# Negated row maxima of one softmax as three bf16 terms in place of two fp32r terms

## The edit

The negated maxima are written as three bf16 terms instead of two fp32r ones. `negpad`, `negT` and `ones` become bf16. VectorE executes four small operations per tile (round to bf16, rest, round the rest, last rest), each waiting for the one ahead of it, where it executed two. `turn_neg` is a product with a bf16 copy of the identity (`ident16`, made by VectorE ahead of the first loads' use) instead of a float32 transpose, and `subtract_max` reads three rows instead of two. The order of work on every engine is otherwise as it was.

```diff
@@ -191,9 +191,10 @@
         keep = sb("keep", [P, T])
         neg_half = sb("neg_half", [P, T])
         rneg = sb("rneg", [P, T, HALVES, ROWTILES, EO])
-        negpad = sb("negpad", [P, T, HALVES, EO, P], F32R)
-        negT = [sb(f"negT{t}", [P, 4 * P], F32R) for t in range(T)]
-        ones = sb("ones", [P, P], F32R)
+        rest = sb("rest", [P, T, HALVES, EO, ROWTILES])
+        negpad = sb("negpad", [P, T, HALVES, EO, P], BF16)
+        negT = [sb(f"negT{t}", [P, 4 * P], BF16) for t in range(T)]
+        ones, ident16 = sb("ones", [P, P], BF16), sb("ident16", [P, P], BF16)
         probs = [sb(f"probs{u}", [P, ROWTILES, 4 * P]) for u in range(4)]
         zeros, warm = sb("zeros", [P, 512], BF16), sb("warm", [P, 1])
         acc = [sb(f"acc{t}", [P, PAIRS, 2 * P]) for t in range(T)]
...
@@ -294,7 +296,8 @@
                 for half in range(HALVES):
                     for e in range(EO):
                         n = 2 * half + e
-                        last = turn(ps[:, l0.bank["turn"][t], n * P:(n + 1) * P], negpad[:, t, half, e, :].bitcast(F32))
+                        last = mm(ps[:, l0.bank["turn"][t], n * P:(n + 1) * P], negpad[:, t, half, e, :], ident16[:], n == 0, n == 3,
+                                  shared=True)
                 last.then_inc(*l0.neg_turned.next(t))
 
             def scores(ph, t, kt):
...
@@ -308,7 +311,7 @@
 
             def subtract_max(t, kt):
                 for j in range(ROWTILES):
-                    at, bank = slice(32 * j, 32 * j + 2), l0.bank["scores"][t, kt][j // 2] + j % 2
+                    at, bank = slice(32 * j, 32 * j + 3), l0.bank["scores"][t, kt][j // 2] + j % 2
                     last = mm(ps[:, bank, :], ones[at, :], negT[t][at, :], False, True, shared=True)
                     if j % 2:
                         last.then_inc(*l0.scores_full[j // 2].next(t, kt))
...
@@ -370,7 +373,7 @@
             max_scores(1, 1)
             pe.wait_ge(*l0.v_seeded.at(1))
             project_v(l0, 1)
-            pe.wait_ge(ident_ready, 1)
+            pe.wait_ge(ident16_ready, 1)
             pe.wait_ge(*l0.neg_low.at(0))
             turn_neg(0)
             pe.wait_ge(*l0.max_done.at(1, 1, 1))
...
@@ -779,17 +782,22 @@
                                         ps[:, at:at + 2, :].rearrange("p j (e n) -> p j e n", e=EO),
                                         AX.X, ALU.max, negate=True).then_inc(*l0.max_done.next(t, half, p))
 
-            def halves_of_neg(t):
-                return (negpad[:, t].rearrange("p f e (j c) -> p f e j c", c=32)[:, :, :, :, i] for i in range(2))
-
-            def neg_high_half(t):
-                high, _ = halves_of_neg(t)
-                nc.vector.tensor_copy(high, rneg[:, t].rearrange("p f j e -> p f e j")).then_inc(*l0.neg_high.next(t))
-
-            def neg_low_half(t):
-                high, low = halves_of_neg(t)
-                nc.vector.tensor_tensor(low, rneg[:, t].rearrange("p f j e -> p f e j"), high.bitcast(F32), ALU.subtract
-                                        ).then_inc(*l0.neg_low.next(t))
+
+            def term(t, i):
+                return negpad[:, t].rearrange("p f e (j c) -> p f e j c", c=32)[:, :, :, :, i]
+
+            def neg_high(t):
+                nc.vector.tensor_copy(term(t, 0), rneg[:, t].rearrange("p f j e -> p f e j")).then_inc(*l0.neg_high.next(t))
+
+            def neg_rest(t):
+                nc.vector.tensor_tensor(rest[:, t], rneg[:, t].rearrange("p f j e -> p f e j"), term(t, 0), ALU.subtract
+                                        ).then_inc(*l0.neg_rest.next(t))
+
+            def neg_middle(t):
+                nc.vector.tensor_copy(term(t, 1), rest[:, t]).then_inc(*l0.neg_middle.next(t))
+
+            def neg_low(t):
+                nc.vector.tensor_tensor(term(t, 2), rest[:, t], term(t, 1), ALU.subtract).then_inc(*l0.neg_low.next(t))
 
             def clip(ph, t, kt, p):
                 at = probs[2 * t + kt][:, 2 * p:2 * p + 2, :]
...
@@ -845,6 +853,7 @@
             dve.wait_ge(ident_ready, 1)
             nc.vector.tensor_reduce(mask[:], ident[:].rearrange("p (j e i) -> p e j i", j=ROWTILES, e=EO), AX.XY, ALU.add
                                     ).then_inc(mask_ready, 1)
+            nc.vector.tensor_copy(ident16[:], ident[:]).then_inc(ident16_ready, 1)
             dve.wait_ge(mask_ready, 1)
             dve.wait_ge(eps_ready, 1)
             dve.wait_ge(loaded["xq0"], 16)
...
@@ -861,9 +870,13 @@
             row_max(0, 1, 0)
             dve.wait_ge(max_ready, 1)
             dve.wait_ge(*l0.max_done.at(0, 1, 0))
-            neg_high_half(0)
+            neg_high(0)
             dve.wait_ge(*l0.neg_high.at(0))
-            neg_low_half(0)
+            neg_rest(0)
+            dve.wait_ge(*l0.neg_rest.at(0))
+            neg_middle(0)
+            dve.wait_ge(*l0.neg_middle.at(0))
+            neg_low(0)
             dve.wait_ge(*l0.max_full[1].at(1, 1))
             row_max(1, 1, 1)
             row_max(1, 1, 0)
...
@@ -871,9 +884,13 @@
             row_max(1, 0, 1)
             row_max(1, 0, 0)
             dve.wait_ge(*l0.max_done.at(1, 0, 0))
-            neg_high_half(1)
+            neg_high(1)
             dve.wait_ge(*l0.neg_high.at(1))
-            neg_low_half(1)
+            neg_rest(1)
+            dve.wait_ge(*l0.neg_rest.at(1))
+            neg_middle(1)
+            dve.wait_ge(*l0.neg_middle.at(1))
+            neg_low(1)
             dve.wait_ge(loaded["wo_l0"], 16)
             nc.vector.tensor_copy(keep[:], keep_u8).then_inc(keep_ready, 1)
             dve.wait_ge(*l0.av_full.at(0, 0, 0))
...
@@ -1112,8 +1129,8 @@
             pool.wait_ge(ident_filled, 1)
             nc.gpsimd.affine_select(out=ident[:], in_=ident[:], compare_op=ALU.not_equal, fill=1.0, base=0,
                                     pattern=[[-1, P]], channel_multiplier=1).then_inc(ident_ready, 1)
-            nc.gpsimd.memset(ones[:].bitcast(F32), 1.0)
-            nc.gpsimd.memset(negpad[:].bitcast(F32), 0.0).then_inc(max_ready, 1)
+            nc.gpsimd.memset(ones[:], 1.0)
+            nc.gpsimd.memset(negpad[:], 0.0).then_inc(max_ready, 1)
             nc.gpsimd.memset(l0.v_ones[:, :, :, DH:], 1.0)
             nc.gpsimd.memset(sa.v_ones[:, :, :, DH:], 1.0)
             nc.gpsimd.memset(ca.v_ones[:, :, :, DH:], 1.0).then_inc(ones_ready, 1)
```

More of the change, by code:

```diff
@@ L8 @@
 F32 = mybir.dt.float32
-F32R = mybir.dt.float32r
 BF16 = mybir.dt.bfloat16
@@ L63 @@
         **dict.fromkeys(("q_full", "k_full", "v_full", "neg_turned", "out_full", "xnT_full", "k_out", "v_seeded",
-                 "v_out", "negT_out", "out_seeded", "xT_out_1", "q_out", "neg_high", "neg_low", "stats_done", "mv_done",
+                 "v_out", "negT_out", "out_seeded", "xT_out_1", "q_out", "neg_high", "neg_rest", "neg_middle", "neg_low", "stats_done", "mv_done",
                  "xn_done", "xT_out_0", "rstd_done", "xg_done", "xo_done"),
@@ L143, in __init__ @@
             self.max_full = signal("max_full_0"), signal("max_full_1")
-            self.max_done, self.neg_high, self.neg_low = signal("max_done"), signal("neg_high"), signal("neg_low")
+            self.max_done, self.neg_high, self.neg_rest = signal("max_done"), signal("neg_high"), signal("neg_rest")
+            self.neg_middle, self.neg_low = signal("neg_middle"), signal("neg_low")
             self.neg_turned, self.negT_out = signal("neg_turned"), signal("negT_out")
@@ L227, in build @@
         zeros_ready, ident_filled, ident_ready = sem("zeros_ready"), sem("ident_filled"), sem("ident_ready")
-        mask_ready, max_ready, ones_ready, half_ready, eps_ready = (sem(n + "_ready") for n in ("mask", "max", "ones", "half", "eps"))
+        mask_ready, max_ready, ones_ready, half_ready, eps_ready, ident16_ready = (
+            sem(n + "_ready") for n in ("mask", "max", "ones", "half", "eps", "ident16"))
         keep_ready, resid0_ready, beta_b2_ready = sem("keep_ready"), sem("resid0_ready"), sem("beta_b2_ready")
```

## What the kernel has to compute

```python
# per core: x and ctx_1024 are (256, 256), 16 heads of 16 columns
# l0: cross-attention of x to ctx_1024, a softmax with its row maximum taken off
scores = einsum('bhqd,bhkd->bhqk', Q, K) / sqrt(16)
attn = jax.nn.softmax(scores, axis=-1)
x = layernorm(attn @ V @ Wo + bo + x)
# then sa and ca: exp(clip(scores, -50, 50)) / sum, no row maximum, each with a layer norm
# then ff: gelu(x @ w1 + b1) @ w2 + b2, layer norm
```

## Baseline

| what | value |
| --- | --- |
| time, median of 3 runs | 89.52 us (88.73 to 98.49) |
| the profiled execution's own time | 88.68 us |
| its span, first to last instruction | 86.9 us |
| PE busy (TensorE matmul) | 75.8 us, 87% of the span |
| DVE busy (VectorE) | 50.0 us, 58% |
| ACT busy (ScalarE) | 42.5 us, 49% |
| chain that ended last, largest shares | PE 57%, DVE 16%, issue 9%, DMA 7% |
| granted TensorE clock over 1.0 to 29.0 us | 1.00 of full speed |

### Profiler output for the unedited kernel

One profiled execution on the slowest core, in us unless ns is written; L12 is line 12 of the kernel. 1 busy time (PEld: TensorE's weight loads), 2 busy tenths in 40 slices (PEclk: granted clock), 3 DMA queues, 4 the chain that ended last, 5 costly groups with the idle time before them and its releaser, 6 DMA issues.

```text
span 86.9 us, 2116 instructions; the slowest of 8 cores (86.1 to 86.9 us)
## 1 busy us (share of the span) xinstructions
PE 75.8 (87%) x901; PEld 56.7 (65%) x901; DVE 50.0 (58%) x123; ACT 42.5 (49%) x74; POOL 20.7 (24%) x35
## 2 busy tenths in 40 slices
PE   3968968998999999999999969599997999999910
PEld 1335636674886869796778846467654999899800
DVE  1030589998008594607699697699997822170070
ACT  6002033217798822386969220892989351743400
POOL 6900000500000203910000400994026326020020
PEclk9999999999999999999999999999999999999998
DMA  0989999889998000000000000000000000001001
GB/s 1 306 162 331 343 352 270 182 174 290 354 370 317 8 0 4 0 8 0 0 8 0 0 0 8 0 0 0 4 8 0 0 0 0 0 8 60 0 0 60
DMA packets 2457, 7.88 MB, mean 91 GB/s; under 512 B 272, under 2 KB 528, under 8 KB 2064
## 3 DMA queue, kind: packets, MB, share of 16 engines
q1 hardware_dynamic: 2448, 7.75, 29.6%
HBM read 7.48 MB, written 0.26 MB: 89 GB/s over the span
## 4 chain that ended last, share of the span: by engine, by line
PE 57%; DVE 16%; issue 9%; DMA 7%; ACT 3%; POOL 2%; SPq 1%; POOLq 1%; DVEq 0%
PE ps L248 55%; DMA qk<-in_qk 7%; DVE rneg L778 7%; DVE probs L796 3%; ACT probs L583 2%; PE ps L251 2%; POOL rstd L1099 2%; DVE xn L825 1%; DVE acc L799 1%; DVE stats L819 1%; SPq L239 1%; POOLq L162 1%; DVE out_rows L838 1%; ACT l_kT L589 1%; ACT sa_normT L607 1%
## 5 line engine op out<-in xcount | busy, mean ns | idle before, releaser
L583 ACT ACTIVATE probs<-ps 128x1024 f32<-128x1024 f32 x24 | 23.6, 1026 | 8.7 <-PE ps L248 8.7
L1099 POOL TENSOR_TENSOR rstd<-mv,neg_half 128x1 f32<-128x1 f32 x8 | 5.1, 635 | 49.2 <-DVE mv L822 49.2
L796 DVE TENSOR_SCALAR probs<-probs 128x1024 f32<-128x1024 f32 x16 | 11.4, 728 | 4.1 <-ACT probs L583 4.1
L778 DVE TENSOR_REDUCE rneg<-ps 128x4 f32<-128x1024 f32 x8 | 9.4, 1219 | 1.0 <-PE ps L248 1.0
L248 PEld LDWEIGHTS ps<-ca_normT,w 128*128 128x128 f32 x64 | 8.4, 191 | 0.7 <-issue 0.2
L799 DVE STREAM_TRANSPOSE acc<-ps 128x256 f32<-128x256 f32 x12 | 5.2, 437 | 6.1 <-PE ps L248 6.0
L248 PE MATMUL ps<-ca_normT,w 128*128 128x128 f32 x64 | 8.7, 277 | 0.0
L819 DVE BATCH_NORM_STATS2 stats<-ps 128x6 f32<-128x256 f32 x8 | 3.5, 433 | 8.7 <-PE ps L248 8.7
L248 PE MATMUL ps<-w,hidden 128*128 128x256 f32 x32 | 8.4, 380 | 0.0
L612 ACT ACTIVATE hidden<-ps,wo_pack 128x128 f32<-128x128 f32 x16 | 5.5, 369 | 5.3 <-PE ps L248 5.2
L248 PEld LDWEIGHTS ps<-w,hidden 128*128 128x128 f32 x32 | 5.4, 191 | 0.4
(11 more groups left out here) (96 smaller groups left out, 126.8 us busy)
## 6 DMA issues: line engine op xcount, KB each, us to landing
w<-in_L_xattn_w SPq DMA_DIRECT2D x2, 1024.0 KB, 19.1
rows<-in_rows SPq DMA_DIRECT2D x1, 1152.0 KB, 15.6
sa_in<-in_sa_in SPq DMA_DIRECT2D x1, 768.0 KB, 9.1
ca_kv<-in_ca_kv SPq DMA_DIRECT2D x1, 512.0 KB, 10.2
xq_pack<-in_xq SPq DMA_DIRECT2D x1, 386.0 KB, 3.7
ck<-in_ck SPq DMA_DIRECT2D x1, 384.0 KB, 5.6
wo_pack<-in_wo_l SPq DMA_DIRECT2D x1, 266.5 KB, 7.1
qk<-in_qk SPq DMA_DIRECT2D x1, 256.0 KB, 6.4
```

Source lines behind the costliest of these rows:

```text
L583: nc.scalar.activation(probs[2 * t + kt][:, 2 * p:2 * p + 2, :], ps[:, at:at + 2, :], ACT.Exp, scale=SCALE).then_inc(*ph.exp_done.next(t, ...
L778: nc.vector.tensor_reduce(rneg[:, t, half, 2 * p:2 * p + 2, :], ps[:, at:at + 2, :].rearrange("p j (e n) -> p j e n", e=EO), AX.X, ALU.max ...
L796: nc.vector.tensor_scalar(at, at, CLIP_LO, CLIP_HI, ALU.max, ALU.min).then_inc(*ph.clip_done.next(t, kt, p))
L1099: nc.gpsimd.tensor_tensor(rstd[:, t:t + 1], mv[:, t, 1:2], neg_half[:, t:t + 1], ALU.pow).then_inc(*rstd_done.next(t))
```

## Expected

VectorE was taken to set the pace where the change acts: 0.84 - 0.3 - 0.2 = 0.3 us later, from about 89.0 to 89.3 us, 8 times in 10 between 88.5 and 90.3; within 2% had chance 0.93.

## Timing with the edit

The edit cost 0.6% of the run time.

The changed kernel took 89.34 us against 88.87 us before, a ratio of 1.006 with a 95% interval of 1.0039 to 1.0081: 0.53 us more by the ratio (0.006 x 88.87), between 0.35 and 0.72 us. Both times are medians of 20 runs; four of the runs before and two of those after took 98.1 to 99.2 us, and the ratio leaves them out.

The account below looks back on a forecast made before the run.

Parts of the forecast that it names:

- The main cause: From the first row maxima to tile 1's turn, VectorE sets the pace; two added dependent operations cost 0.42 us per tile.
- nothing absorbs tile 0's operations: On VectorE, tile 0's added operations stand ahead of tile 1's row maxima and delay them in full.
- 0.84 us for VectorE: Two added operations per tile, 0.21 us each, start the turn of tile 1 0.84 us later.
- the turn: On TensorE, the float32 turn of 0.66 us was estimated at half in bf16, giving back 0.3 us.
- the step that failed: Subtraction ahead of tile 0's first exponential: a 512-column product takes 0.21 us in bf16, some 0.4 in fp32r; 0.2 back.
- the start of the sum: Base of the forecast: about 89.0 us, the middle of the undisturbed times before, 88.7 to 89.5.
- The slower end that was named: TensorE's savings miss the chain and added operations take twice 0.21 us each: 1.7 us more, 90.8 us.
- the off-path parts: The copy of the identity and the smaller GpSimd fills lie in the time of the first loads and cost nothing.
- The subtraction of tile 1: The last score block's subtraction gains another 0.2 us, none counted: tile 0's output projection stands between, waiting for ScalarE and VectorE.

## Looking back

### Why the prediction was right in its frame and short in its size

**The main cause, as predicted in kind.** The change made the kernel 0.53 us slower (0.35 to 0.72) because VectorE writes each tile's negated maxima in four dependent small operations instead of two, at a point where VectorE sets the pace and TensorE waits for it. The kernel before with these two operations per tile added and nothing else got 0.91 us longer between the second pair of row maxima and the exponential that waits for them, and 0.71 us slower (0.45 to 0.98). The changed kernel without them was 0.17 us faster than the kernel before (ratio 0.9981, 0.9965 to 0.9997).

**Right: nothing absorbs tile 0's operations.** The prediction was that the operations added to tile 0 delay the row maxima of tile 1 in full. They did, and all that follows moved: the next row maxima came 0.48 us later behind tile 0's first operation, and the turn of tile 1 (the product on TensorE that transposes its negated maxima) 0.52 us later behind tile 1's.

**Mis-sized: 0.84 us for VectorE.** That was four added operations at 0.21 us. It was 1.00 by the trace. The added operations alone cost 0.91, some 0.23 us each. The rest, about 0.09 us, I had left out: a cast and a subtraction that write bf16 last 0.20 and 0.23 us, where those that write fp32r last 0.18 and 0.19.

**Right: the turn.** In bf16 it was estimated to give 0.3 us back, half of its 0.66, and it gave 0.27: the scores behind it start 0.32 us after the turn does and started 0.59 us after it. The other runs agree: 0.32 and 0.33 us in the two with the bf16 turn, 0.58 and 0.59 in the two with the float32 turn.

**Wrong: the step that failed, 0.2 us given back by the subtraction ahead of the first exponential.** (The subtraction is the product that adds the negated maxima to the scores.) I had taken the fp32r product of 512 columns to hold the array for some 0.4 us, against 0.21 in bf16, and had no run for it. The starts of the records mislead in the same way: the next scores' products start 0.42 us after the subtraction in fp32r (22.74 to 23.16) and 0.22 us after it in bf16 (23.34 to 23.56). But the subtraction gave back 0.01 us. In fp32r four products are recorded as 0.60 us long and starting 0.78 us after the scores, in bf16 as 0.40 us long and starting 0.97 us after them, and in both the exponential starts 1.39 to 1.40 us after the scores. With the subtraction alone put back to fp32r in the changed kernel, the stretch from the second pair of row maxima to the exponential was 10.86 us against 10.85. I infer that the 0.2 us by which the fp32r record is longer are a wait for the scores' products, which run until 23.11, and not work; the equal ends show that it costs nothing, not what it is. The Trainium skill, "FP8 and Floating Point Precision", section "TensorE Precision Notes", says that reduced-precision FP32 is read as four bytes and cut to FP22, and that true FP32 takes four passes. If fp32r is that reduced precision, the trace agrees: the fp32r products held the exponential up no longer (1.40 us from the scores) than the bf16 ones (1.39), with no sign of further passes.

**The sum.** 0.84 - 0.3 - 0.2 = 0.34 us was forecast; the trace has 1.00 - 0.27 - 0.01 = 0.72, and the times 0.53. The measured interval ends at 0.72. The other 0.2 us are not regained behind the exponential, since from there to the end all cores take 63.5 to 63.7 us in both kernels. They lie in the start, which the stretch leaves out and which moves with the loads: the first row maxima began anywhere from 9.53 to 10.32 us on the eight cores before, and from 9.47 to 10.00 after, and the time is that of the core that starts last. The mean span of the eight cores, which a single late core sways less, rose by 0.72 us with the subtraction in fp32r, in step with its stretch (0.73). That the slowest core started earlier by chance, and not by the change, is likely but not shown.

**Wrong: the start of the sum, so that the number 89.3 came near the measured 89.34 by luck.** It was formed from a start of 89.0 us, which was 0.13 above the measured 88.87, plus a step that was about 0.2 too small. Against the first median of 89.52 us, of three runs, it read as a small gain, while the sum behind it said later by 0.3 us, and later is what came. The step had to be given as the result, and the base with its scatter apart.

**The slower end that was named did not come.** It had the savings miss the chain and each added operation take twice 0.21 us. The added ones took 0.23 us each, and the turn's saving arrived. (From 89.0 us it adds up to 90.7, not 90.8.)

**Right: the off-path parts.** The cast of the identity (2.33 us) ended at 4.50 us, and VectorE's next operation, at 6.35, waited for TensorE and not for it; alone in the kernel before, the cast moved the time by a ratio of 1.0008 (0.9988 to 1.0029). The fills on GpSimd cost nothing either, though they were no shorter in bf16. The subtraction of tile 1, counted at nothing, gave nothing.

### What to carry to other kernels

On a stretch where VectorE sets the pace, a small dependent operation costs its full 0.21 to 0.24 us however little it moves (16 elements per partition here), so exchanging one more term for a cheaper matmul has to be paid from what the matmul's successor really gains. Read that gain from the starts of the work that waits for the matmul, not from the length of matmul records, which here differed by 0.2 us with the same end. Of this change the bf16 turn gave time (0.27 us) and the second pair of operations took more (0.91 us), and bf16 in the subtraction is worth nothing. The turn can be had without the second pair only with two bf16 terms, that is with less exact maxima, and the gain was then 0.17 us.

### What the runs showed of the hardware that I had not expected

**A 128x128 cast that lasted 2.33 us.** VectorE's copy of the identity to bf16 started at 2.17 us, while GpSimd filled `negpad`, and ended at 4.50, when GpSimd's last fill (4.32 to 4.42) was over; in the kernel before with only the cast added it was 2.16 to 4.48. GpSimd's fills kept their lengths (0.95 and 0.52 us). The Trainium skill, "SBUF — State Buffer", section "Who interferes with whom", says that copies and casts of VectorE can enter modes that need the port pair shared with GpSimd, and that whoever issues first keeps it for its whole instruction while the other fully blocks. The trace agrees, and shows more: the cast, which started 0.14 us after the first of them, ended only behind five fills in a row. VectorE's reduction over the same 128x128 numbers, beside a fill too, took 0.29 us (1.97 to 2.26). That the cast waited and did not merely run slowly is inferred from where it ended; it was not run beside an idle GpSimd.

**Fills go by elements, not bytes.** GpSimd's fill of `negpad`, 1024 elements per partition, took 0.95 us in bf16 as in float32 (0.952 and 0.951). Two of 512 elements agree: 0.53 us in bf16 (`zeros`) and 0.53 in float32 (`l_v_ones`).

**Weight loads of 128 columns took 93 ns in bf16 and 185 in fp32r**, for the same `negT` products. The Trainium skill, "TensorE: Matmul & The Clock Gate", section "Weight-path perf modes — Fast Weight Load (FWL) and DoubleRow", says that fast loading is on with 128 weights that are not FP32, with about twice the speed measured; the two lengths agree, with fp32r on the side of FP32. It gave no time here, since the exponential came no earlier.
